# A gated cross-attention and mixture-of-experts block on eight cores: one accumulator for the heads, the mean as a product, two head pairs weighed as one group, and a new order of instructions

## The chip, the cores and the metric

The kernel runs on the 8 cores of one Trainium2 chip. Four sequences of 256 tokens are spread over them, two cores for each sequence, 128 tokens a core; the cores never talk to each other. The metric is the device time of the slowest core, in microseconds (us); less is better. Cores 0 to 3 lie on one die, 4 to 7 on the other.

A core has five engines that run side by side, each through its own list of instructions in order: TensorE (PE, matrix products; its weight loads are shown as PEld), VectorE (DVE), ScalarE (ACT), GpSimd (POOL) and SyncE (SP, which issues the DMAs). They meet only at semaphores.

## The reference, cut to what matters

```python
# per sequence: x [256,128] own tokens, ctx [256,128] context; 8 heads of 64; 8 experts, top 2
ln = layer_norm(layernorm(x))          # "latents"; they give the queries and half of the keys
xn = layer_norm(ctx)                   # the context gives the other half of the keys
q  = ln @ Wq * 64**-0.5
k  = concat(rope(xn @ Wk), ln @ Wk);  v = concat(xn @ Wv, ln @ Wv)      # 512 keys
x1 = x + tanh(g0) * (softmax(q @ k.T) @ v) @ Wo                         # per head, summed over heads
z  = (x1 - mean(x1)) / sqrt(var(x1) + 1e-5)
r  = top-2 of softmax(z @ Wr + br), made to sum to 1
x2 = x1 + tanh(g1) * sum_e r[e] * (relu(z @ W1[e] + b1[e]) @ W2[e] + b2[e])
```

## The kernel before, in words

Each core holds its 128 own tokens as the partition dimension of everything that is per query, and all 512 keys. Values are never projected: the kernel weighs the normed tokens themselves with the probabilities (`weigh_keys`) and applies Wv and Wo of a head afterwards as one 128x128 product (`project_out`, with `w_vo` = Wv·Wo of that head from `value_output_products`).

The steps of attention, by the names that the text uses. Heads come in four pairs p, head h belongs to pair h//2, and a pair shares 128 partitions, 64 for each head.

- `project_context`, `project_latents`, `project_queries`: PE makes keys and queries of a pair (128 rows in the contraction). `rope_products` (DVE) multiplies the context's keys by cosine and sine; POOL (`turn_keys`) shifts the sine part by blocks of 32 partitions and adds it. Pair 0 goes without POOL, with a second set of queries.
- `scores(p)`: two products, one for each head of the pair. Head c has its queries and keys on partitions 64c to 64c+63, so these products have a contraction of 64 rows, half of the array each. `value_output_products` is made of eight such products of 64 rows as well. In the profile they read 64x128, 64x256 or 64x512; all other products read 128x...
- `score_max` (DVE), `softmax_exp` (ACT), then `transpose_probs(h)`: four PE transposes into one PSUM bank; `turned_probs` (ACT) copies the bank to `pt_hi` in the reduced format fp32r, and `turned_probs_lo` (DVE) stores the rest in `pt_lo`.
- `weigh_keys(p)`: for each of four tiles of 128 keys three fp32r products (hi·hi, lo·hi, hi·lo) accumulate in one PSUM bank, for both heads of the pair at once: 12 products of 256 columns for a pair, lines 272 to 274.
- `weighed_keys(h)` (ACT) copies the result out of PSUM to `u_t`, `project_out(h)` (PE, line 344) multiplies it by `w_vo`, and `add_head(h)` (DVE, lines 615 and 619) scales it by the head's 1/sum and adds it to one of two accumulators, `acc_even` or `acc_odd`.

After the last head: the two accumulators and minus the mean are added up in PSUM by three transposing products (lines 455, 457, 459), which give `centred_t`, the centred tokens turned. In the meantime DVE adds the accumulators (line 743) and works out the variance and `z_rstd`, its inverse root. PE starts on the experts with `centred_t` (line 363), spreads `z_rstd` by a product (line 466), and from the fourth expert on uses the finished z. The experts' products (lines 363 and 377) and the sum over experts on DVE (line 807) follow to the end.

There is no scheduler. The order of each engine's list is written out by hand at the end of its block, and so are the banks: each step names one of the eight PSUM banks in a table (`score_banks`, `turn_banks` and so on). A step on a bank that is still being read waits, by a semaphore, for the reader; these waits stand between the calls. `keep_warm` issues small products with no use, before the first data and around the three closing products.

The tail of PE's list for attention is written as

```python
            weigh_keys(3)
            pe.wait_ge(u_ok[5], 1)
            project_out(4)
            project_out(5)
            ...
            project_out(6)
            ...
            project_out(7)
            keep_warm(WARM_NORM)
```

Of the kernel before, what the change touches and what calls it, by code (L numbers as in the profile page):

```python
# [11 lines left out]
P = 128  # L12
# [40 lines left out]
def flamingo_kernel(nc, dims, tokens_in, small_in, rope_in, qk_in, wvo_in, b2_in, w12_in, out):  # L53
# [10 lines left out]
    with ExitStack() as ctx:  # L64
# [48 lines left out]
        pt_hi = sb("pt_hi", [P, NP, KT, 2, P], F32R)  # L113
        pt_lo = sb("pt_lo", [P, NP, KT, 2, P], F32R)
        u_t = sb("u_t", [P, NP, 2, P])

        acc_even = sb("acc_even", [P, D])
        acc_odd = sb("acc_odd", [P, D])
# [5 lines left out]
        z_sums = sb("z_sums", [P, 2])  # L124
        z_neg_mean = sb("z_neg_mean", [P, 1])
# [25 lines left out]
        HIGH_ORDER = (0, 1, 3, 2, 4, 5, 7, 6)  # L151
        banks = [bank(f"bank{n}") for n in range(8)]

        ctx_turn_banks = [banks[7], banks[6]]
        lat_turn_banks = [banks[3], banks[2]]
        key_ctx_banks = [banks[6], banks[0], banks[2], banks[6]]
        key_lat_banks = [banks[3], banks[4], banks[5], banks[1]]
        query_banks = [banks[4], banks[1], banks[7], banks[0]]
        keys_bank = banks[5]
        vo_banks = [banks[1], banks[2]]  # L160
        score_banks = [banks[3], banks[4], banks[0], banks[7], banks[3], banks[7], banks[2], banks[1]]
        turn_banks = [banks[6], banks[4], banks[6], banks[5], banks[5], banks[7], banks[3], banks[5]]
        u_banks = [banks[4], banks[0], banks[7], banks[6]]
        y_banks = [banks[2], banks[3], banks[4], banks[1], banks[7], banks[3], banks[2], banks[4]]

        warm_bank, centred_bank, wide_bank, logit_bank = banks[6], banks[5], banks[7], banks[4]
        up_banks = [banks[6], banks[0], banks[1], banks[2]]
        down_banks = [banks[3], centred_bank, logit_bank]
# [5 lines left out]
        shifted_ok = sem("shifted_ok")  # L174
        turn_added = sem("turn_added")
        ident_ok = sem("ident_ok")
        ld_w12 = [sem(f"ld_w12_{e}") for e in range(E)]
# [26 lines left out]
        sums_ok = sem("sums_ok")  # L204
# [3 lines left out]
        u_mm = [sem(f"u_mm{n}") for n in range(NP)]  # L208
        u_ok = [sem(f"u_ok{n}") for n in range(NH)]
        y_mm = [sem(f"y_mm{n}") for n in range(NH)]  # L210
        even_added, odd_added = sem("even_added"), sem("odd_added")
# [21 lines left out]
        Z_STEPS = 6 + ROOT_STEPS - 1  # L233
# [667 lines left out]
```

## Time and profile before

| | |
|---|---|
| time of the runs | 56.07 us, median of 2 (56.02 and 56.12) |
| the profiled execution | 55.74 us; its slowest core spans 53.9 us |
| cores 0 to 3, span and mean granted PE clock | 53.7, 53.7, 53.2, 53.9 us at 0.85 |
| cores 4 to 7 | 48.4, 48.8, 48.9, 49.8 us at 1.00 |
| busy on the slowest core (3) | PE 50.3 us (94%), PEld 44.2, DVE 32.0, ACT 27.8, POOL 12.4 |
| chain that ended last | PE 94%, DVE 1% |
| DMA | 6.44 MB, nearly all landed by 24 us |

The span runs from a core's first to its last instruction; the time holds 1.8 us more around it. All numbers of the trace below are of core 3 unless another core is named. The granted clock is the share of TensorE's full clock that the chip let through: 1.00 is 2.4 GHz.

### The profile page before, as it was taken

Reading aid. Unit: us, or ns where it says so; the run is one execution under the profiler, and the core shown is the slowest. Engines: PE = TensorE matmul, PEld = TensorE weight load, DVE = VectorE, ACT = ScalarE, POOL = GpSimd, SP = SyncE. Lnnn points to the kernel's source line nnn. Section 1 sums busy time; section 2 is a strip of 40 time slices with the busy share of each in tenths; the row PEclk is TensorE's granted clock in tenths of the full one; section 3 lists DMA queues with packets and bytes.
Section 4 is the critical chain, followed back from the end, with each engine's and each line's share of the span. In section 5 each row is a group of like instructions: output and inputs, shape, how many; then the busy total and the mean of one; then the engine's idle time right before and its main releaser. Section 6 shows DMA issues by size and latency. Waiting matters only on the chain.

```text
span 53.7 us, 1025 instructions; the slowest of 8 cores (48.4 to 53.9 us)
## 1 busy us (share of the span) xinstructions
PE 50.3 (94%) x338; PEld 44.2 (82%) x338; DVE 32.0 (59%) x101; ACT 27.8 (52%) x80; POOL 12.4 (23%) x27
## 2 busy tenths in 40 slices
PE   2999999999999999999999999999999999999920
PEld 1767889876777539999999987999999999999900
DVE  0079355896985799778495088639988420214420
ACT  3713494630799548799833202004999826627000
POOL 4100200688888100000000000000000999300000
PEclk9999999998888888888888888888888888888888
DMA  0464799999999999992000000000000000000001
GB/s 0 132 172 123 181 153 267 272 299 287 311 345 369 299 360 351 332 339 113 27 0 0 0 0 12 0 0 0 0 0 0 0 0 0 0 0 0 0 0 49
DMA packets 2740, 6.44 MB, mean 120 GB/s; under 512 B 432, under 2 KB 1328, under 8 KB 2736
## 3 DMA queue, kind: packets, MB, share of 16 engines
q1 hardware_dynamic: 2736, 6.39, 39.1%
q8 instruction: 2, 0.03, 0.3%
q14 instruction: 2, 0.02, 0.1%
HBM read 6.32 MB, written 0.07 MB: 119 GB/s over the span
## 4 chain that ended last, share of the span: by engine, by line
PE 94%; DVE 1%; issue 0%; POOL 0%; POOLq 0%
PE bank L363 17%; PE bank L377 16%; PE bank L349 11%; PE bank L328 8%; PE bank L308 6%; PE bank L344 4%; PE bank L272 4%; PE bank L284 4%; PE bank L273 4%; PE bank L274 4%; PE bank L279 3%; PE bank L292 2%; PE bank L322 2%; PE bank L312 1%; PE bank L316 1%; PE bank L314 1%
## 5 line engine op out<-in xcount | busy, mean ns | idle before, releaser
L377 PE MATMUL bank<-w,hidden 128*128 128x128 f32 x64 | 9.4, 308 | 0.0
L377 PEld LDWEIGHTS bank<-w,hidden 128*128 128x128 f32 x64 | 9.0, 223 | 0.0
L349 PE MATMUL bank<-warm 128*128 128x256 bf16 x30 | 6.6, 397 | 1.1 <-POOL warm L818 1.1
L508 ACT ACTIVATE probs<-bank,neg_max 128x512 f32<-128x512 f32 x8 | 5.5, 685 | 3.9 <-DVE neg_max L593 3.9
L847 POOL TENSOR_TENSOR b_parts<-b,r_w 128x1024 f32<-128x1024 f32 x1 | 1.9, 1897 | 24.0 <-DVE r_w L798 24.0
L527 ACT ACTIVATE hidden<-bank,small 128x128 f32<-128x128 f32 x20 | 5.7, 365 | 3.1 <-PE bank L377 3.0
L807 DVE SCALAR_TENSOR_TENSOR y_acc<-bank,r_w,y_acc 128x128 f32<-128x128 f32 x7 | 2.5, 351 | 7.0 <-PE bank L377 6.9
L363 PE MATMUL bank<-z_t,w 128*128 128x128 f32 x40 | 6.2, 308 | 0.0
L349 PEld LDWEIGHTS bank<-warm 128*128 128x128 bf16 x30 | 4.1, 140 | 2.5 <-POOL warm L818 1.1
L363 PEld LDWEIGHTS bank<-z_t,w 128*128 128x128 f32 x40 | 5.8, 223 | 0.0
L830 POOL COPY k_shifted<-k_parts 32x256 f32<-32x256 f32 x12 | 4.7, 396 | 4.3 <-DVE k_parts L589 3.7
L604 DVE TENSOR_TENSOR pt_lo<-bank,pt_hi 128x512 fp32r<-128x512 f32 x8 | 5.4, 684 | 0.6 <-ACT pt_hi L513 0.6
L593 DVE TENSOR_REDUCE neg_max<-bank 128x1 f32<-128x512 f32 x8 | 5.2, 683 | 0.8 <-PE bank L316 0.5
L527 ACT ACTIVATE hidden<-up_scaled,small 128x128 f32<-128x128 f32 x12 | 3.7, 386 | 3.6 <-DVE up_scaled L735 3.6
L272 PE MATMUL bank<-pt_hi,keys_hi 128*128 128x256 f32 x16 | 5.3, 329 | 0.0
L328 PEld LDWEIGHTS bank<-ident,probs 128*128 128x128 f32 x32 | 4.2, 156 | 1.1 <-issue 0.9
L513 ACT ACTIVATE pt_hi<-bank 128x512 fp32r<-128x512 f32 x8 | 4.8, 597 | 0.5 <-PE bank L328 0.4
L328 PE MATMUL bank<-ident,probs 128*128 128x128 f32 x32 | 4.9, 307 | 0.0
L273 PE MATMUL bank<-pt_lo,keys_hi 128*128 128x256 f32 x16 | 4.9, 305 | 0.0
L274 PE MATMUL bank<-pt_hi,keys_lo 128*128 128x256 f32 x16 | 4.9, 305 | 0.0
L363 PE MATMUL bank<-centred_t,w 128*128 128x128 f32 x24 | 3.8, 316 | 0.0
L308 PE MATMUL bank<-k_all,queries 64*128 64x512 f32 x12 | 3.6, 715 | 0.0
(111 smaller groups left out, 82.8 us busy)
## 6 DMA issues: line engine op xcount, KB each, us to landing
w<-in_w SPq DMA_DIRECT2D x8, 512.0 KB, 13.2
qk<-in_qk SPq DMA_DIRECT2D x4, 128.0 KB, 4.7
wvo_raw<-in_wvo SPq DMA_DIRECT2D x1, 512.0 KB, 7.0
b<-in_b SPq DMA_DIRECT2D x1, 512.0 KB, 16.1
tokens<-in_tokens SPq DMA_DIRECT2D x2, 128.0 KB, 2.2
rope<-in_rope SPq DMA_DIRECT2D x1, 256.0 KB, 4.4
out_x<-y_acc SPq DMA_DIRECT2D x1, 64.0 KB, 1.6
small<-in_small SPq DMA_DIRECT2D x1, 31.0 KB, 3.1
```

Of the source, the lines that this page charges most:

```text
L272: T.matmul(dst, lhs[0], rhs[0], start=start, stop=False)
L273: T.matmul(dst, lhs[0], rhs[1], start=False, stop=False)
L274: return T.matmul(dst, lhs[1], rhs[0], start=False, stop=stop)
L308: T.matmul(sims[:], queries[rows(c), p + 1, :], k_all[rows(c), p, :], start=True, stop=True).then_inc(sim_ok[p], 1)
L328: last = T.transpose(turn_banks[h][:, tile(kt)], probs[:, h, tile(kt)], ident)
L349: T.matmul(dst[:, tile(0, 2)].rearrange("p (t q) -> p t q", q=P), warm[:], warm[:].rearrange("p (t q) -> p t q", t=1).broadcast_to([P, 2, ...
L363: last = T.matmul(up_banks[e % len(up_banks)][:, tile(t)], w12[:, e, tile(t)], (centred_t if e < EARLY else z_t)[:], start=True, stop=True)
L377: last = T.matmul(down_banks[e % len(down_banks)][:, 0:D], hidden[:, e % HIDDEN, t, :], w12[:, e, H + t * D:H + (t + 1) * D], start=t == 0 ...
L508: A.activation(probs[:, h, :], score_banks[h][:], ACT.Exp, bias=neg_max[:, h:h + 1], accum_out=sums[:, h:h + 1]).then_inc(exp_ok[h], 1)
L527: A.activation(hidden[:, e % HIDDEN, t, :], up_scaled[:, e, t, :] if e < EARLY else up_banks[e % len(up_banks)][:, tile(t)], ACT.Relu, bia ...
L593: V.tensor_reduce(neg_max[:, h:h + 1], score_banks[h][:], AX.X, ALU.max, negate=True).then_inc(max_ok[h], 1)
L604: V.tensor_tensor(pt_lo[:, h // 2, :, h % 2, :], turn_banks[h][:].rearrange("p (k q) -> p k q", k=KT), pt_hi[:, h // 2, :, h % 2, :], ALU. ...
```

## The change

- `pt_hi` and `pt_lo` are laid out with all heads of one key tile side by side, and pairs 0 and 1 are weighed as one group of four heads: 12 products of 512 columns in place of 24 of 256. Pairs 2 and 3 keep 12 products of 256 columns each. `weigh_keys` is split into two halves, so that other work can stand between them.
- One accumulator, `x_acc`, takes all heads in the order 0 to 7; each addition waits for the one before. DVE's sums of the halves (lines 742 and 743) go. The closing products are two: `x_acc` turned, and its row sum `z_sum` against a diagonal of -1/128, `mean_ident`, which POOL makes with two instructions.
- The first rotated pair's addition moves from POOL to DVE (`add_shifted(1)`); POOL shifts pairs 1 and 2 back to back. `query_scale(1)`, `query_scale(3)` and `value_output(0)` move from DVE to ACT. ACT's tanh, with its table load, moves behind the copies of queries and keys.
- Every bank table and the order on PE, ACT and DVE are new.

```diff
-        score_banks = [banks[3], banks[4], banks[0], banks[7], banks[3], banks[7], banks[2], banks[1]]
+        score_banks = [banks[4], banks[0], banks[5], banks[3], banks[2], banks[4], banks[0], banks[6]]
...
+        GROUP = (slice(0, 4), slice(0, 4), slice(4, 6), slice(6, 8))
+        def u_part(h):
+            return u_banks[h // 2][:, tile(h - GROUP[h // 2].start)]
...
-            def weigh_keys(p):
-                pe.wait_ge(keys_lo_ok, 1)
-                for h in (2 * p, 2 * p + 1):
-                    pe.wait_ge(pt_lo_ok[h], 1)
-                for kt in range(KT):
-                    last = three(u_banks[p][:, 0:2 * P], [k[:, kt, :] for k in (keys_hi, keys_lo)],
-                                 [p_t[:, p, kt].rearrange("p h q -> p (h q)") for p_t in (pt_hi, pt_lo)],
+            def weigh_keys(p, half):
+                heads = GROUP[p]
+                if half == 0:
+                    pe.wait_ge(keys_lo_ok, 1)
+                    for h in range(heads.start, heads.stop):
+                        pe.wait_ge(pt_lo_ok[h], 1)
+                for kt in range(half * QT, (half + 1) * QT):
+                    last = three(u_banks[p][:, tile(0, heads.stop - heads.start)], [k[:, kt, :] for k in (keys_hi, keys_lo)],
+                                 [p_t[:, kt, heads].rearrange("p h q -> p (h q)") for p_t in (pt_hi, pt_lo)],
                                  start=kt == 0, stop=kt == KT - 1)
...
-            pe.wait_ge(even_added, NP)
-            T.matmul(centred_bank[:, 0:P], acc_even[:], ident, start=True, stop=False)
-            pe.wait_ge(odd_added, NP)
-            T.matmul(centred_bank[:, 0:P], acc_odd[:], ident, start=False, stop=False)
-            pe.wait_ge(z_step, 1)
-            T.matmul(centred_bank[:, 0:P], z_neg_mean[:].broadcast_to([P, P]), ident, start=False, stop=True).then_inc(centred_tr, 1)
+            pe.wait_ge(mean_ident_ok, 2)
+            pe.wait_ge(head_added, NH)
+            T.matmul(centred_bank[:, 0:P], x_acc[:], ident, start=True, stop=False)
+            T.matmul(centred_bank[:, 0:P], z_sum[:].broadcast_to([P, P]), mean_ident[:], start=False, stop=True).then_inc(centred_tr, 1)
...
-                acc, added = (acc_odd, odd_added) if h % 2 else (acc_even, even_added)
-                if h > 1:
-                    dve.wait_ge(added, h // 2)
...
+                if h:
+                    dve.wait_ge(head_added, h)
+                V.scalar_tensor_tensor(x_acc[:], y_banks[h][:, 0:D], head_scale[:, h:h + 1], x_acc[:] if h else tokens[:, OWN, :], ALU.mult, ALU.add,
+                                       accum_out=z_sum[:] if h == NH - 1 else None).then_inc(head_added, 1)
...
-            dve.wait_ge(even_added, NP)
-            dve.wait_ge(odd_added, NP)
-            step(V.tensor_scalar(z_neg_mean[:], z_sums[:, 0:1], z_sums[:, 1:2], -1.0 / D, ALU.add, ALU.mult))
-            step(V.tensor_tensor(x_acc[:], acc_even[:], acc_odd[:], ALU.add))
-            step.wait()
+            dve.wait_ge(head_added, NH)
             step(V.bn_stats(z_bn6[:], x_acc[:]))
```

How the order moves instructions, at the places that the prediction speaks of. The number at a row's start is the place in the list; consecutive instructions of one kind are one row, with their count.

PE before, from the last projection of the context (line 279) to the first weighing (line 272); 308 and 312 to 316 are the scores, 322 the value-output products, 284 projections of latents, 328 transposed probabilities:

```order
13 L279 MATMUL bank<-keys_t,qk 128x256
14 L312 MATMUL bank<-k_all,queries 128x256 x2
15 L314 MATMUL bank<-k_parts,queries 128x256 x2
16 L316 MATMUL bank<-k_parts,queries 128x256 x2
17 L308 MATMUL bank<-k_all,queries 128x512 x2
18 L322 MATMUL bank<-wvo_raw 128x128 x8
19 L284 MATMUL bank<-keys_t,qk 128x256
20 L328 MATMUL bank<-ident,probs 128x128 x8
21 L284 MATMUL bank<-keys_t,qk 128x256
22 L308 MATMUL bank<-k_all,queries 128x512 x4
23 L328 MATMUL bank<-ident,probs 128x128 x8
24 L272 MATMUL bank<-pt_hi,keys_hi 128x256
```

PE after, the same place; lines 311 and 315 to 319 are the scores, 325 the value-output products, 282 and 287 projections, 331 transposed probabilities, 275 the first weighing:

```order
17 L317 MATMUL bank<-k_parts,queries 128x256 x2
18 L319 MATMUL bank<-k_parts,queries 128x256 x2
19 L311 MATMUL bank<-k_all,queries 128x512 x2
20 L282 MATMUL bank<-keys_t,qk 128x256
21 L287 MATMUL bank<-keys_t,qk 128x256 x2
22 L331 MATMUL bank<-ident,probs 128x128 x8
23 L311 MATMUL bank<-k_all,queries 128x512 x2
24 L331 MATMUL bank<-ident,probs 128x128 x8
25 L325 MATMUL bank<-wvo_raw 128x128 x8
26 L311 MATMUL bank<-k_all,queries 128x512 x2
27 L331 MATMUL bank<-ident,probs 128x128 x4
28 L275 MATMUL bank<-pt_hi,keys_hi 128x512
```

The scores of pairs 2 and 3 stood together and the value-output products behind the scores of pair 1; now the scores of pair 2 stand alone between transposes, and the value-output products stand ahead of the scores of pair 3.

PE before, from the last tile of the last weighing to the closing products; 344 is `project_out`:

```order
74 L272 MATMUL bank<-pt_hi,keys_hi 128x256
75 L273 MATMUL bank<-pt_lo,keys_hi 128x256
76 L274 MATMUL bank<-pt_hi,keys_lo 128x256
77 L344 MATMUL bank<-w_vo,u_t 128x128 x4
78 L349 MATMUL bank<-warm 128x256 x3
79 L455 MATMUL bank<-ident,acc_even 128x128
80 L457 MATMUL bank<-ident,acc_odd 128x128
81 L459 MATMUL bank<-ident,z_neg_mean 128x128
```

PE after, the same place, from the `project_out` of head 4 (line 350); 275 to 277 are the last two tiles of weighing:

```order
62 L350 MATMUL bank<-w_vo,u_t 128x128
63 L275 MATMUL bank<-pt_hi,keys_hi 128x256
64 L276 MATMUL bank<-pt_lo,keys_hi 128x256
65 L277 MATMUL bank<-pt_hi,keys_lo 128x256
66 L275 MATMUL bank<-pt_hi,keys_hi 128x256
67 L276 MATMUL bank<-pt_lo,keys_hi 128x256
68 L277 MATMUL bank<-pt_hi,keys_lo 128x256
69 L350 MATMUL bank<-w_vo,u_t 128x128 x3
70 L355 MATMUL bank<-warm 128x256 x3
71 L458 MATMUL bank<-ident,x_acc 128x128
72 L459 MATMUL bank<-mean_ident,z_sum 128x128
```

Of the four `project_out` behind the last weighing, that of head 4 now stands between its two halves, and three are left behind it.

DVE before, from the last `pt_lo` copies to the statistics of the tokens:

```order
35 L604 TENSOR_TENSOR pt_lo<-bank,pt_hi 128x4x128 x2
36 L619 SCALAR_TENSOR_TENSOR acc_odd<-bank,head_scale,acc_odd 128x128
37 L619 SCALAR_TENSOR_TENSOR acc_even<-bank,head_scale,acc_even 128x128 x2
38 L619 SCALAR_TENSOR_TENSOR acc_odd<-bank,head_scale,acc_odd 128x128
39 L619 SCALAR_TENSOR_TENSOR acc_even,z_sums<-bank,head_scale,acc_even 128x128
40 L619 SCALAR_TENSOR_TENSOR acc_odd,z_sums<-bank,head_scale,acc_odd 128x128
41 L742 TENSOR_SCALAR z_neg_mean<-z_sums 128x1
42 L743 TENSOR_TENSOR x_acc<-acc_even,acc_odd 128x128
43 L745 BN_STATS z_bn<-x_acc 128x6
```

DVE after:

```order
31 L607 TENSOR_TENSOR pt_lo<-bank,pt_hi 128x4x128 x2
32 L614 SCALAR_TENSOR_TENSOR x_acc<-bank,head_scale,x_acc 128x128 x6
33 L614 SCALAR_TENSOR_TENSOR x_acc,z_sum<-bank,head_scale,x_acc 128x128
34 L729 BN_STATS z_bn<-x_acc 128x6
35 L731 BN_AGGR z_mv<-z_bn 128x2
```

The additions of the heads alternated between two accumulators; now each reads what the one before it wrote, and the two instructions between the last addition and the statistics are gone.

## Rows read from the trace of the kernel before

**Rows 1.** Span and mean granted TensorE clock of two cores.

```profile
core 3: 53.9 us, clock 0.852
...
core 7: 49.8 us, clock 1.000
```

**Rows 2.** Stretches of core 3: busy us by engine, granted clock, DMA share.

```profile
15.00:20.00 5.00, 5.00 (x25) 2.80 (x24) 3.95 (x9) 3.71 (x10) 2.31 (x6) 0.81 1.01 334
20.00:25.00 5.00, 5.00 (x39) 5.00 (x39) 4.28 (x9) 4.33 (x13) 0.00 (x0) 0.81 0.94 318
```

**Rows 3.** Chain that ended last, core 3: start us, us, what (x records).

```profile
13.15 1.05 PE bank L308 x4
14.20 1.06 PE bank L322 x16
15.26 0.74 PE bank L284 x2
16.01 1.05 PE bank L328 x8
17.05 0.53 PE bank L284 x2
17.58 2.32 PE bank L308 x8
19.91 1.21 PE bank L328 x8
21.11 0.14 PE bank L272
...
22.72 1.05 PE bank L328 x8
```

**Rows 4.** Timeline of PE on core 7: start us, us, line, operation, records.

```profile
13.94 1.02 PE L308 MATMUL bank<-k_all,queries 64*128 64x512 f32 x4
14.80 1.06 PE L322 MATMUL bank<-wvo_raw 64*128 64x128 f32 x16
```

**Rows 5.** Chain on core 7, start and end of the first weighing.

```profile
21.18 0.12 PE bank L272
...
22.61 0.87 PE bank L328 x8
```

**Rows 6.** Timeline of core 3, end of attention, all engines.

```profile
30.39 0.30 PE L274 MATMUL bank<-pt_hi,keys_lo 128*128 128x256 f32 x1
...
30.73 0.45 ACT L517 ACTIVATE u_t<-bank 128x128 f32<-128x128 f32 x2 [1.42 <-PE bank L274]
31.00 0.35 DVE L619 SCALAR_TENSOR_TENSOR acc_even<-bank,head_scale,acc_even 128x128 f32<-128x128 f32 x1 [1.52 <-PE bank L344]
...
31.72 0.35 DVE L619 SCALAR_TENSOR_TENSOR acc_even<-bank,head_scale,acc_even 128x128 f32<-128x128 f32 x1
...
31.99 0.35 DVE L619 SCALAR_TENSOR_TENSOR acc_odd<-bank,head_scale,acc_odd 128x128 f32<-128x128 f32 x1
...
32.51 0.45 PE L457 MATMUL bank<-ident,acc_odd 128*128 128x128 f32 x2
...
32.90 0.29 DVE L745 BATCH_NORM_STATS2 z_bn<-x_acc 128x6 f32<-128x128 f32 x1
```

**Rows 7.** Timeline of DVE on core 3: last root step, first sums over experts.

```profile
34.40 0.35 DVE L650 SCALAR_TENSOR_TENSOR z_rstd<-z_q,z_rstd 128x1 f32<-128x1 f32 x2
...
41.73 0.35 DVE L807 SCALAR_TENSOR_TENSOR y_acc<-bank,r_w,x_acc 128x128 f32<-128x128 f32 x1
42.19 0.35 DVE L807 SCALAR_TENSOR_TENSOR y_acc<-bank,r_w,y_acc 128x128 f32<-128x128 f32 x1
```

**Rows 8.** Timeline of PE on core 3: the product that spreads z_rstd.

```profile
35.36 0.44 PE L466 MATMUL bank<-ident,z_rstd 128*128 128x128 f32 x2
```

**Rows 9.** Costliest groups, core 3: line, operation, count | busy us, mean ns | idle before.

```profile
L604 DVE TENSOR_TENSOR pt_lo<-bank,pt_hi 128x512 fp32r<-128x512 f32 x8 | 5.4, 686 | 0.6 <-ACT pt_hi L513 0.6
...
L513 ACT ACTIVATE pt_hi<-bank 128x512 fp32r<-128x512 f32 x8 | 4.8, 597 | 0.5 <-PE bank L328 0.4
```

More of the change, by code:

```diff
@@ L112, in flamingo_kernel @@
         tanh_gates = sb("tanh_gates", [P, 2])
-        pt_hi = sb("pt_hi", [P, NP, KT, 2, P], F32R)
-        pt_lo = sb("pt_lo", [P, NP, KT, 2, P], F32R)
+        pt_hi = sb("pt_hi", [P, KT, NH, P], F32R)
+        pt_lo = sb("pt_lo", [P, KT, NH, P], F32R)
         u_t = sb("u_t", [P, NP, 2, P])
-        acc_even = sb("acc_even", [P, D])
-        acc_odd = sb("acc_odd", [P, D])
         x_acc = sb("x_acc", [P, D])
@@ L173, in flamingo_kernel @@
         turned_ok = sem("turned_ok")
-        shifted_ok = sem("shifted_ok")
-        turn_added = sem("turn_added")
+        shifted_ok = {n: sem(f"shifted_ok{n}") for n in range(1, NP)}
+        turn_added = {n: sem(f"turn_added{n}") for n in range(1, NP)}
         ident_ok = sem("ident_ok")
+        mean_ident_ok = sem("mean_ident_ok")
         ld_w12 = [sem(f"ld_w12_{e}") for e in range(E)]
@@ L416, in _ @@
+            pe.wait_ge(q_ok[3], 1)
+            project_context(3)
             project_latents(2)
[L417 to L429 removed]
@@ L430, in _ @@
-            transpose_probs(5)
-            pe.wait_ge(pt_lo_ok[3], 1)
-            transpose_probs(4)
-            project_out(1)
-            weigh_keys(1)
-            pe.wait_ge(pt_lo_ok[4], 1)
+            project_latents(3)
+            transpose_probs(1)
+            transpose_probs(0)
+            scores(2)
+            transpose_probs(3)
+            transpose_probs(2)
+            pe.wait_ge(rope_ok[3], 1)
+            pe.wait_ge(pt_lo_ok[1], 1)
+            value_output_products()
+            pe.wait_ge(pt_lo_ok[0], 1)
@@ L436, in _ @@
+            scores(3)
+            transpose_probs(5)
+            weigh_keys(0, 0)
+            pe.wait_ge(vo_ok[1], 1)
+            transpose_probs(4)
+            weigh_keys(0, 1)
+            pe.wait_ge(vo_ok[0], 1)
             transpose_probs(7)
-            pe.wait_ge(odd_added, 1)
             transpose_probs(6)
+            project_out(2)
             project_out(0)
             project_out(3)
-            weigh_keys(2)
-            project_out(2)
-            weigh_keys(3)
-            pe.wait_ge(u_ok[5], 1)
+            weigh_keys(2, 0)
@@ L512, in turned_probs @@
                 act.wait_ge(trp_ok[h], 1)
[L513 removed]
+                A.activation(pt_hi[:, :, h, :], turn_banks[h][:].rearrange("p (k q) -> p k q", k=KT), ACT.Copy).then_inc(pt_hi_ok, 1)
             def weighed_keys(h):
[L516 to L517 removed]
+                act.wait_ge(u_mm[GROUP[h // 2].start // 2], 1)
+                A.activation(u_t[:, h // 2, h % 2], u_part(h), ACT.Copy).then_inc(u_ok[h], 1)
             def relu(e):
```

198 lines of the change are left out of this document (90 added, 108 removed).

## The prediction

> **What bounds the kernel now.** I read the cores first. Core 3 is the slowest at 53.9 us with a mean granted clock of 0.852, core 7 needs 49.8 us at 1.000 [rows 1], so the time is made on the die whose TensorE is held back, and core 3 is the core to sum on. The stretches of core 3 [rows 2] show PE busy all 5.00 of 5.00 us at a clock of 0.81, while DVE and ACT, the next in line, have 0.7 to 1.3 us free in each 5. The chain of waits says the same: piece after piece of it is PE following PE [rows 3]. So a microsecond of PE's own time is a microsecond of the result, and an instruction on DVE, ACT or POOL costs only where PE stands still for it.
>
> Next I ask what PE's microseconds are. At 0.81 a pair of 512-column scores takes 1.05 us, that is 0.263 us for each of its four records, and eight transposes take 1.05 [rows 3]. With those prices at hand some pieces are too long, and always the first of a kind: the projection of 256 columns takes 0.74 behind the value-output products but 0.53 behind transposes; four scores take 2.32 where twice 1.05 is 2.10; the transposes behind them take 1.21 where 1.05 is usual [rows 3]. Each of these stands where PE goes from products with 64 rows of contraction (scores, value-output products) to products with 128, or back. Within a kind (scores, then value-output products, 1.05 and 1.06) nothing is lost. So entering a block of half-row products costs 0.22 us, leaving one 0.16 to 0.21: **0.38 to 0.43 us for a block**. The trace names no waiting partner at these places, which is why I take it as a property of the switch and not as a late operand.
>
> The Trainium skill, "TensorEngine Tiling (Array Packing)", section "Key Properties", says that a change of the tiling mode drains TensorE. It speaks against this change: by that rule every extra block of half-row products pays again, and the sum below is +0.80; were the lost times ordinary waits, it would be +0.40 or less. The trace agrees with the rule by its three long pieces of 0.74, 2.32 and 1.21.
>
> **The change, part by part.** The sum is made on the profiled execution (core 3, 53.9 us span, 55.74 us time).
>
> *One more block of half-row products.* Before there are two blocks: scores 0, scores 1, value-output; then scores 2 and 3. After there are three: scores 0 and 1; scores 2 alone; value-output and scores 3. The work inside is the same. Cost: one entry and one exit, 0.22 + 0.18 = **+0.40 us**. Bounds: 0.38 to 0.43 by the rows; 0 if the lost time were in fact a wait for an operand that the new order has ready earlier (then up to 0.6 us of the old losses would go as well, a gain). I take 0.40, since the three places agree whatever the operand.
>
> *Pairs 0 and 1 as one group of 512 columns.* 24 products of 256 columns become 12 of 512. On core 3 the twelve products of the first weighing take (22.72 - 21.11)/12 = 0.134 us each [rows 3], and a record of 512 columns takes 0.263. So 12 x (2 x 0.134 - 0.263) = **-0.06 us**. At the full clock there is more to gain: (22.61 - 21.18)/12 = 0.119 us for 256 columns [rows 5] against (14.80 - 13.94)/4 = 0.215 for 512 [rows 4], 12 x 0.023 = -0.28 us, and that is my lower bound; the upper one is 0. Half of the weight loads go too, but at 0.134 a product is already as long as its columns: 256 x 0.263/512 = 0.132. Splitting the group for transposes of heads 4 and 5 costs nothing; the pieces on either side of transposes are of normal length.
>
> The Trainium skill, "TensorE: Matmul & The Clock Gate", section "Back-to-back issue gap", gives about 131 ns for each product of 512 columns in a sustained stream of load and product. The scores' records say 215 and 263 ns, and the sum would differ by 1.6 us; it has a place among the rivals.
>
> *The `project_out` of head 4 moves ahead of the last half of weighing.* This is the least visible piece. When the last weighing ends (30.39 + 0.30 = 30.69), ACT needs to copy heads 6 and 7 out of PSUM (30.73, two in 0.45) before PE can load them; DVE starts the additions of heads 4, 6, 7 at 31.00, 31.72, 31.99 [rows 6]. So y of head 6 is ready 0.98 us behind the weighing, and this is set by the copy and the load, not by the products of heads 4 and 5, which fit in that time (2 x 0.267; they free DVE for 31.00 and 31.27). Before, both were free of cost there. Now only head 5 stands in this gap and head 4 lengthens the stretch ahead of it, by half of the 0.53 us that a product of 256 columns takes [rows 3]. **+0.27 us**, bounds 0 (if the new place happened to cover something) and 0.32 (its operand arrives 0.49 behind the weighing of pair 2 by the pattern of [rows 6], and the half weighing that covers it lasts 0.80, so it is in time, if not by much).
>
> *One accumulator.* Before, the additions of heads 6 and 7 started 0.27 us apart though each takes 0.35 [rows 6]; they do not depend on each other and overlap in the pipe. An addition that needs the one before starts 0.46 us behind it, as the first two sums over experts show: 41.73, then 42.19 [rows 7]. Head 7's y comes 0.27 us behind head 6's, so the last addition now starts 0.46 - 0.27 = **+0.19 us** later. Bounds 0.08 (if the step is only the 0.35 of the addition itself) and 0.19. The earlier additions have room.
>
> *Two closing products for three, and no separate mean.* The product of `acc_even` stood in the wait for head 7 and cost nothing, so nothing is won by its going. Behind the last addition PE had two products to do, `acc_odd` (started 32.51, 0.17 behind the end of the addition at 32.34 [rows 6]) and the mean, and it has two now. The mean was ready while `acc_odd` ran. **0**. Bounds -0.27 to 0.
>
> *Statistics without lines 742 and 743.* `bn_stats` started at 32.90, 0.56 us behind the addition [rows 6]; now it can start about 0.11 behind. `z_rstd` is 0.45 us earlier relative to it. But it was complete at 34.75 [rows 7] and PE came to its product at 35.36 [rows 8]: 0.6 us of slack. **0.** What would be late next is PE itself.
>
> *Moves between DVE, ACT and POOL.* The copies of queries 1 and 3 and of one half of `w_vo` go to ACT, the first rotated addition to DVE, the tanh with its table load behind the copies. In all ACT gets about 1.2 us more between 9 and 22 us, which is hidden as long as PE never waits. I laid the new order out on core 3's prices: PE has something ready at each place. The place with least room is in the rivals. **0.** Bounds 0 to 0.4. Ahead of the scores the work is only permuted; the projection of context 3 moves behind the drop of the clock and scores 0 before it, one for the other.
>
> Sum: 0.40 - 0.06 + 0.27 + 0.19 = **+0.80 us**. Everything from the closing products to the end is PE work in the same order, so it moves as one piece. The profiled execution would take 56.5 us with a span of 54.7. The median of the runs is 0.33 above the profiled one, so the forecast for it is 56.07 + 0.80 = **56.9**; I take 56.8, since more of the bounds lie below than above. That is +1.4%, inside the 2% that a measurement of this kernel tells from no change.
>
> **The rivals.**
>
> *The losses were waits, or the gaps are refilled.* If half-row blocks are free and the group gains as at the full clock, the sum is 0.80 - 0.40 - 0.22 = +0.18: 56.25 us. If the waits of before go too, about 55.7. For: each of the three places has an operand from another engine ahead of it. Against: on PE nothing is named as released by it. Chance 0.15.
>
> *512 columns for the price of 256.* If the stream of wider products is bound by something else than columns, 12 x 0.134 = 1.6 us goes: 0.80 - 1.60 = -0.8, 55.3 us. Against: the scores at 0.263 per record. Chance 0.03. The page on TensorE named above would give this result.
>
> *The clock.* All of this is at 0.81. If the chip grants the full clock, the slowest core is of core 7's kind: 49.8 + 1.84 = 51.6, and with 0.7 us for the same terms 52.3. Nothing in the edit asks for it, but the other die had it with the same program [rows 1]. Chance 0.10, and the only way to more than 2% faster.
>
> *A new wait on the other side.* The last weighing waits for `pt_lo` of head 6. Behind the end of the transposes of head 6, PE has 3 x 0.267 + 0.80 + 0.27 + 0.80 = 2.67 us of work before it. Meanwhile DVE adds head 0 first, whose y comes 0.53 behind the transposes (0.05 to start, 0.35), then the two `pt_lo` copies at 0.60 to 0.68 each [rows 9]: 0.58 + 0.35 + 1.3 = 2.2. The room is 0.45 us. ACT's copies of 0.60 [rows 9] for heads 7 and 6 with one `u_t` between them end at about 1.0 and fit. If DVE or ACT runs 0.8 us behind my layout, the wait is 0.35 and the result 57.2; 1.1 us behind gives 57.5, 2.6% slower. It decides from 0.45 us on. For: ACT carries 1.2 us more than before. Chance 0.16 for this or a like wait on the way.
>
> **How the numbers follow.** The forecast has 0.56, and 56.8 is its value. Its own bounds are 56.4 to 57.1. With the refill (56.25 or less) and part of the slower case the range is 55.7 to 57.5; outside are the clock, the cheap 512 and the far end of the slow side. Faster by over 2% (below 54.95): 0.11. Slower by over 2% (above 57.19): 0.17. Within: 0.72.
>
> **What would show it.** In the profile after: the first product behind each of six switches 0.16 to 0.22 longer than its kind, at scores 2 alone above all; 0.26 us for each fp32r product of 512 columns; about 1.0 us between the end of the last weighing and the addition of head 6, with one idle stretch of some 0.4 us on PE in it; the last two additions 0.46 apart; the product of `z_rstd` not waiting. It is wrong if PE shows other waits between 12 and 31 us, if the granted clock differs, or if a switch costs nothing.

## The result and the profile after

| | before | after |
|---|---|---|
| median (lowest to highest, runs) | 55.81 us (55.43 to 56.12, 10) | 51.76 us (50.99 to 52.62, 11) |
| ratio | | 0.9195, 95% interval 0.9124 to 0.9265 |
| profiled execution, span of the slowest core | 55.74, 53.9 us | 51.77, 49.7 us |

The forecast was 56.8 us, in a range of 55.7 to 57.5. The time is 4.05 us below before, outside the range. The cores of the profiled execution of after, with their span and mean granted clock, answer to [rows 1]:

```profile
core 3: 48.6 us, clock 1.000
...
core 5: 49.7 us, clock 0.999
...
core 7: 48.3 us, clock 1.000
```

No core is at 0.85 any more. In [rows 1], core 7 of the kernel before had the clock of 1.00 and took 49.8 us, about what the slowest core takes now. Stretches of core 5 (busy us by engine, granted clock, DMA share), the answer to [rows 2]:

```profile
15.00:20.00 5.00, 5.00 (x43) 3.36 (x41) 5.00 (x12) 4.78 (x13) 2.80 (x7) 1.00 1.02 333
20.00:25.00 5.00, 5.00 (x31) 4.06 (x30) 3.41 (x9) 4.69 (x14) 0.00 (x0) 1.00 0.89 318
```

PE is as full as before, but its clock stands at 1.00 where it stood at 0.81. The chain on core 5 (start us, us, what), to be laid beside [rows 3] and [rows 5]:

```profile
15.48 0.87 PE bank L331 x8
16.35 1.06 PE bank L311 x4
17.41 1.03 PE bank L331 x8
18.44 1.09 PE bank L325 x16
19.53 0.86 PE bank L311 x4
...
20.98 0.23 PE bank L275
```

The steps of the forecast are all there, priced at the full clock: four scores alone cost 1.06 behind transposes and 0.86 behind other half-row products (entry 0.20), eight transposes 1.03 behind scores and 0.87 otherwise (exit 0.16). So the extra work has come, and it is outweighed by a clock that the profiled execution of before had on one die only. The questions for the runs: is the sum right at one clock, and did the edit give the clock?

### The profile page after: what moved, and what is told of

Same layout as the page of the kernel before. It is cut to its first block, busy times and chain, and to the rows that moved or that the text cites. A ratio compares the mean times of both kernels' runs of the same rounds, so it can differ in the third digit from the quotient of the medians.

```text
span 49.0 us, 993 instructions; the slowest of 8 cores (48.3 to 49.7 us)
## 1 busy us (share of the span) xinstructions
PE 44.5 (91%) x324; PEld 37.1 (76%) x324; DVE 30.7 (63%) x96; ACT 28.6 (58%) x83; POOL 12.3 (25%) x28
## 4 chain that ended last, share of the span: by engine, by line
PE 77%; DMA 10%; SPq 2%; DVE 2%; issue 1%; ACT 1%; DVEq 0%
PE bank L369 15%; PE bank L383 15%; DMA qk<-in_qk 10%; PE bank L331 8%; PE bank L311 6%; PE bank L282 4%; PE bank L275 4%; PE bank L277 4%; PE bank L276 4%; PE bank L287 4%; PE bank L350 3%; PE bank L295 2%; PE bank L325 2%; DVE x_acc L614 1%; PE bank L315 1%
## 5 line engine op out<-in xcount | busy, mean ns | idle before, releaser
L383 PE MATMUL bank<-w,hidden 128*128 128x128 f32 x64 | 8.0, 275 | 0.0
L383 PEld LDWEIGHTS bank<-w,hidden 128*128 128x128 f32 x64 | 7.5, 192 | 0.0
L355 PE MATMUL bank<-warm 128*128 128x256 bf16 x30 | 5.5, 344 | 1.1 <-POOL warm L802 1.1
L369 PE MATMUL bank<-z_t,w 128*128 128x128 f32 x40 | 5.3, 275 | 0.0
L369 PEld LDWEIGHTS bank<-z_t,w 128*128 128x128 f32 x40 | 4.9, 192 | 0.0
L275 PE MATMUL bank<-pt_hi,keys_hi 128*128 128x256 f32 (+1 forms) x12 | 4.3, 362 | 0.0
L592 DVE TENSOR_TENSOR k_parts<-bank,rope 128x512 f32<-128x512 f32 x4 | 2.7, 686 | 2.1 <-PE bank L282 2.1
L277 PE MATMUL bank<-pt_hi,keys_lo 128*128 128x256 f32 (+1 forms) x12 | 3.8, 320 | 0.0
L276 PE MATMUL bank<-pt_lo,keys_hi 128*128 128x256 f32 (+1 forms) x12 | 3.8, 318 | 0.0
L517 ACT ACTIVATE u_t<-bank 128x128 f32<-128x128 f32 x8 | 1.8, 280 | 3.2 <-PE bank L277 3.2
## 6 DMA issues: line engine op xcount, KB each, us to landing
w<-in_w SPq DMA_DIRECT2D x8, 512.0 KB, 11.7
```

Of the source, the lines that this page charges most:

```text
L275: T.matmul(dst, lhs[0], rhs[0], start=start, stop=False)
L276: T.matmul(dst, lhs[0], rhs[1], start=False, stop=False)
L277: return T.matmul(dst, lhs[1], rhs[0], start=False, stop=stop)
L355: T.matmul(dst[:, tile(0, 2)].rearrange("p (t q) -> p t q", q=P), warm[:], warm[:].rearrange("p (t q) -> p t q", t=1).broadcast_to([P, 2, ...
L369: last = T.matmul(up_banks[e % len(up_banks)][:, tile(t)], w12[:, e, tile(t)], (centred_t if e < EARLY else z_t)[:], start=True, stop=True)
L383: last = T.matmul(down_banks[e % len(down_banks)][:, 0:D], hidden[:, e % HIDDEN, t, :], w12[:, e, H + t * D:H + (t + 1) * D], start=t == 0 ...
```

## The experiments

Each table row below is one kernel's runs beside those of the kernel before on the same chip. Cores lose the clock in pairs (0 and 1, 2 and 3, 4 and 5, 6 and 7), so "fallen" counts pairs of cores with a mean clock near 0.85 over all its executions (0.81 from the fall on, 1.00 before it). The time of a run is that of the slowest core, and one fallen pair sets it.

| | fallen pairs | times, us |
|---|---|---|
| before, chip I | 54 of 60 | 55.79 (11 runs), 55.75 (4) |
| before, chip II | 9 of 20 | 55.58 (5) |
| before, chip III | 26 of 44 | 55.69 (11), one of them 50.5 with no pair fallen |
| before, chip IV | 26 of 44 | 55.56 (11) |
| before, first measurement | not recorded, 2 of 4 in the profiled execution | 55.81 (10), none under 55.43 |
| after, first measurement | 0 of 48 | 51.77 (12) |
| after, chip III | 7 of 28 | two at 51.66 and 51.98 with no pair fallen; five at 56.37 to 56.91 |
| after, chip IV | 4 of 28 | three at 51.8 to 51.99; four at 56.33 to 56.66 |

**1. The tanh, both ways (chip I).** The edit moved ACT's tanh with its table load, so that fell under suspicion first.

```diff
 (before)                         (after, the other way round)
-            gates_tanh()         +            gates_tanh()
             ...                               ...
+            gates_tanh()         -            gates_tanh()
```

> The kernel before, with ScalarE's tanh and its 1.28 us table load moved behind the copies of queries and keys, as in the changed kernel. If the early start of ScalarE's copies is what keeps the granted clock at 1.00, the die that fell to 0.81 stays at 1.00 and the time is 51 to 52 us. If the clock falls for another reason (TensorE's own order, the weighing, what follows), it still falls at 11.5 to 12 us and the time is 55.4 to 56.1 us.

> The changed kernel, with the tanh and its table load back at the head of ScalarE's list. By the theory of the early copies one die falls to 0.81 again and the time is above 55 us. By any other it stays at 1.00 and the time within 0.5 us of 51.8: TensorE waits for the first scaled queries 0.1 to 0.4 us at most.

The first gave 55.75 us, ratio 0.9970 (0.9927 to 1.0013), 35 of 36 pairs fallen: nothing. The second gave 56.72 us against 55.79, ratio 1.0148 (1.0037 to 1.0260), with 10 of 12 pairs fallen. For a while this looked like the proof that the tanh holds the clock; experiment 5 took that back. It is worth more as the changed kernel seen at the clock of 0.81. The chain of its core 3 (span 54.7 us, clock 0.853):

```profile
13.57 0.74 PE bank L282 x2
...
16.42 1.27 PE bank L311 x4
17.69 1.21 PE bank L331 x8
18.89 1.29 PE bank L325 x16
20.18 1.05 PE bank L311 x4
21.23 0.68 PE bank L331 x4
21.91 0.27 PE bank L275
...
23.49 0.53 PE bank L331 x4
...
31.29 0.02 issue
...
32.30 0.36 DVE x_acc L614
...
32.79 0.37 DVE x_acc L614 x2
...
33.29 0.52 PE bank L458 x2
...
36.74 2.79 PE bank L369 x20
```

Against the scores' 1.05 and the transposes' 1.05 this shows each new block of half-row products entered at 0.22 to 0.24 and left at 0.15 to 0.16. Six products of 512 columns take 1.58 us (21.91 to 23.49). The last weighing ends at 31.29, where [rows 6] has 30.69: +0.60. Its last two additions start 0.49 apart, the closing product starts at 33.29 against 32.51: +0.78. The span is 54.7 against 53.9: **+0.8 us, the sum of the forecast**, and it was built up in the places that the forecast named. Over all cores at this clock the medians are 54.6 us (20 cores) against 53.7 (78), +0.9.

**2. The order of products ahead of the scores, alone (chip I).** PE's list up to `scores(1)` in the changed kernel's order. DVE's product of context 3, which needs that projection, moves behind three maxima; all else is as before.

```diff
+            project_context(1)
             project_queries(1)
-            project_context(1)
+            keys_to_tokens(1)
             project_latents(0)
+            project_queries(2)
+            project_context(2)
             pe.wait_ge(q_ok[0], 1)
             project_latents(1)
-            keys_to_tokens(1)
-            project_context(2)
-            project_queries(2)
...
-            pe.wait_ge(rope_ok[0], 1)
-            project_context(3)
             scores(0) ... scores(1)
+            pe.wait_ge(rope_ok[0], 1)
+            project_context(3)
...
-            rope_products(3)   # DVE
             score_max(0) ... score_max(3)
+            rope_products(3)   # DVE
```

> The kernel before, with TensorE's order up to the scores of pair 1 as in the changed kernel: the projection of context 3 behind the scores instead of ahead, the rest of the projections permuted; one more block of half-row products results. If the stretch of projections ahead of the first scores is what makes the clock fall, it stays at 1.00 and the time is 51 to 52.5 us. If not, 55.8 plus 0.4 for the extra block, about 56.2 us.

Four runs: 51.62 and 51.78 us with no pair fallen, 56.84 and 57.13 with one; 2 of 16 pairs, on the chip where the kernel before had 54 of 60. The ratio of the two runs at the full clock to the runs of before, which all had fallen pairs, is 0.9246 (0.9133 to 0.9359). So the gain comes without the accumulator, the group of 512 columns, the closing products or the late tanh. In this kernel PE also stands still ahead of the scores, for 0.7 us on most cores (0.38 to 0.73), until ACT has copied the latents' keys. On core 3:

```profile
10.82 0.70 PE L312 MATMUL bank<-k_all,queries 64*128 64x256 f32 x4 [0.72 <-ACT k_all L491]
```

That pause could be the cause, so one was made by a wait in the kernel before, at two places:

```diff
+            pe.wait_ge(turn_added, 1)     # ahead of scores(0)
```

> The kernel before, with one more wait: TensorE waits ahead of the first scores for GpSimd's first rotated keys, about 1 us, at 11.4 to 12.4 us of the span. If the fall of the clock comes from a long stretch of TensorE without a pause on all cores of a die, this pause prevents it, and the time is about 51.5 + 1 = 52.5 us. If the fall comes from something else, the time is 55.8 + 1 = 56.8 us, and the fall sits at the same place or later.

```diff
+            pe.wait_ge(rope_ok[2], 1)     # ahead of project_queries(3)
```

> The kernel before with a pause of TensorE about 0.8 us long ahead of the projection of queries 3, at 10.3 us of the span, about 0.6 us earlier than the pause that did not help. If the clock falls for what TensorE did up to 11 us, an earlier pause keeps it at 1.00: time about 52 us. If pauses do not matter, 56.6 us.

57.51 us (ratio 1.0281, 1.0158 to 1.0404) and 56.73 (1.0186, 1.0147 to 1.0225), each with 11 of 12 pairs fallen. PE is idle for 0.63 to 1.14 us in the first, until 11.7 to 12.7 us, and for 0.61 us in the second, until 10.5 to 11.2 us. In the old order, a pause at these places buys no clock and costs its own time and more. In the first, on seven of the eight cores, the clock even falls while PE stands still. Core 5 (the second number is PE's busy time, the third from the end the granted clock):

```profile
11.40:11.60 0.20, 0.16 (x1) 0.00 (x0) 0.20 (x2) 0.00 (x0) 0.20 (x1) 1.00 1.00 410
11.60:11.80 0.20, 0.00 (x0) 0.00 (x0) 0.20 (x1) 0.00 (x0) 0.17 (x1) 0.81 0.89 287
```

**3. The place of the projection of context 3 (chip I).** In the kernel before moved behind `scores(1)` (with DVE's product of context 3 behind three maxima), with and without the late tanh; in the changed kernel moved back ahead of the scores.

```diff
-            pe.wait_ge(rope_ok[0], 1)
-            project_context(3)
             scores(0) ... scores(1)
+            pe.wait_ge(rope_ok[0], 1)
+            project_context(3)
```

> The kernel before with one projection moved: context 3 behind the scores of pair 1 instead of ahead of the scores of pair 0, and the product with cosine and sine behind three maxima on VectorE; nothing else. It makes one more block of half-row products. If it is this projection ahead of the scores (0.43 us more of full-row products in the first stretch) that lets the clock fall, the clock stays at 1.00 and the time is about 51.8 us. If it takes the late tanh as well, the clock falls in most pairs of cores and the time is 55.8 + 0.4 = 56.2 us.

> The same move of the projection of context 3, and in addition the tanh with its table load behind the copies of queries and keys. If the two together are what separates the two kernels, the clock stays at 1.00 in all cores and all runs and the time is about 51.8 us. If the banks, GpSimd's order or the rest of the change are needed too, the clock falls and the time is 56.2 us.

> The changed kernel with the projection of context 3 back ahead of the scores of pair 0 (the queries of pair 3 in another bank, so that no wait is added). If the place of this projection decides, the clock falls to 0.81 and the time is 56.3 to 56.9 us. If the late tanh alone protects this kernel, the clock stays at 1.00 and the time is 51.8 us.

56.54 us (ratio 1.0194, 1.0056 to 1.0332; 12 of 12 fallen), 56.57 (11 of 12) and 57.26 (1.0248, 1.0167 to 1.0330; 11 of 12). None of them kept the clock. The first one is one more block of half-row products, and lets the term be read by itself; its chain on core 3:

```profile
11.84 1.34 PE bank L308 x4
13.18 0.74 PE bank L279 x2
13.93 1.29 PE bank L322 x16
```

Entry 0.23 at L322 (1.29 for the 1.06 of [rows 3]) and exit 0.21 at L279 (0.74 for 0.53), together 0.44 beside the forecast 0.40. The median is 0.79 us above before, that of the cores at the clock of 0.81 is 54.25 us against 53.6. The rest is in the first row: `scores(1)`, reached earlier now, takes 1.34 where 1.05 was usual [rows 3], on all eight cores. Its loads start 0.11 to 0.12 us behind the end of POOL's addition of the rotated keys, on all eight again. On core 3:

```profile
10.97 0.73 POOL L832 TENSOR_TENSOR k_all<-k_parts,k_shifted 128x256 f32<-128x256 f32 x1
11.81 0.37 PEld L308 LDWEIGHTS bank<-k_all,queries 64*128 64x128 f32 x4 [0.48 <-DVE queries L628]
```

The profile names DVE's copy of queries, but that had ended at 11.31. So PE waited for POOL here, and 0.29 for the wait and 0.44 for the block make up most of the 0.79.

**4. Parts of the changed kernel undone (chip II).** `query_scale(1)` and `(3)` back on DVE; `add_shifted(1)` back on POOL; the first projections in the old order; pairs 0 and 1 weighed apart, with 24 products of 256 columns.

```diff
-            query_scale(1)   # ACT        -            add_shifted(1)   # DVE
-            query_scale(3)                +            add_shifted(1)   # POOL
+            query_scale(1)   # DVE
+            query_scale(3)                -GROUP = (slice(0, 4), slice(0, 4), ...
...                                        +GROUP = (slice(0, 2), slice(2, 4), ...
```

> The changed kernel with the scaled copies of queries 1 and 3 back on VectorE. If the late tanh and the late projection of context 3 are all it takes, the clock stays at 1.00 and the time is 51.5 to 52.2 us. If this part of the edit is needed for the clock too, it falls to 0.81 and the time is 56.5 us or more.

> The changed kernel with the first rotated addition back on GpSimd and its order of shifts as before. TensorE then waits for the scores of pair 1 up to 0.4 us. If GpSimd's order has no part in the clock, it stays at 1.00 and the time is 51.8 to 52.4 us; if it has, 56.5 us or more.

> The changed kernel with the order of the projections as before, except context 3, which stays behind the scores. If the inner order of the projections has no part in the clock, 1.00 and 51.8 us; if it has (it is what the kernel before with context 3 and tanh late still lacked), 0.81 and 56.5 us or more.

> The changed kernel with pairs 0 and 1 weighed apart, 24 products of 256 columns in place of 12 of 512, in one bank, the transposes of head 4 between them. If the clock depends only on what happens before 12 us of the span, it stays at 1.00; the time then is 51.8 plus 24 x 0.119 - 12 x 0.23, 0.1 us more. If the wider products are what keeps the clock up (half the weight loads), it falls and the time is over 56 us.

Medians 56.80, 56.69, 57.31 and 56.28 us with 7 of 20, 6 of 20, 6 of 20 and 3 of 16 pairs fallen, against 9 of 20 for the kernel before: no part stands out. The changed kernel itself was not run on this chip, so these counts tell nothing of a part's share in the clock. Where no pair had fallen, single runs gave 52.09 (second), 52.89 (third) and 52.13 us (fourth). The last kernel prices the group at the full clock. Its chain on core 3, then that of the changed kernel (the control of experiment 5):

```profile
20.47 0.12 PE bank L275
...
21.89 0.44 PE bank L331 x4
```

```profile
20.29 0.23 PE bank L275
...
21.68 0.44 PE bank L331 x4
```

Twelve products of 256 columns take 1.42 us, six of 512 take 1.39. The whole group wins 0.06 us, at this clock too.

**5. The control (chip III).** The changed kernel itself, unchanged; the early tanh and the early context 3 once more; and `project_out(4)` back behind the last weighing.

```diff
             weigh_keys(3, 0)
-            project_out(4)
             weigh_keys(3, 1)
+            project_out(4)
```

> The changed kernel itself, unchanged, as the control of this chip. If it holds the full clock by its own order, no pair of cores falls in any run and the time is 51 to 52.6 us, as in its 12 runs so far. If it only makes the fall less likely, some runs have a pair at 0.81 and take 56 to 57 us, where the others take 51.8.

> The changed kernel with the tanh and its table load early, a second time, beside the control. If the early table load makes the fall more likely, more pairs of cores fall than in the control (10 of 12 the first time), and the median is 56 to 57 us. If it was the chip, the counts are alike.

> The changed kernel with the projection of context 3 ahead of the first scores, a second time, beside the control. If its place matters, more pairs fall than in the control (11 of 12 the first time), median 56.5 to 57.5 us. If it was the chip, the counts are alike.

> The changed kernel with project_out of head 4 back behind the last weighing, one line moved. By the prediction's third term it is 0.21 us faster than the control at the full clock (0.27 at 0.81); by the rival, that it covered something where it stands, no difference or slower. The clock should behave as in the control, since nothing ahead of 28 us changes.

The control fell: 56.57 us in the median of 7, **above** the 55.69 of the kernel before, with 51.66 and 51.98 in the two runs in which no pair had fallen. The others have medians of 56.48, 54.36 and 52.26 us, and these differ mainly by how many of their runs were free of fallen pairs (2 of 6, 3 of 6, 5 of 8). Their times by clock are alike: 51.65, 52.03 and 51.81 us without a fallen pair, 56.70, 56.47 and 56.74 with one. In pairs, 6 of 24, 4 of 24 and 4 of 32 fell, beside the control's 7 of 28. So on this chip neither the tanh nor context 3 shows a part in it. On chip I the same two edits had 21 of 24 pairs fallen, and the changed kernel was not run there beside them. One execution of the second shows both kinds side by side, its cores:

```profile
core 0: 54.1 us, clock 0.853
core 1: 54.6 us, clock 0.853
...
core 5: 49.7 us, clock 1.000
core 6: 54.6 us, clock 0.854
core 7: 54.3 us, clock 0.855
```

and two of them at the moment of the fall, core 0 first, then core 1 (busy us by engine, granted clock):

```profile
11.40:11.60 0.20, 0.20 (x4) 0.02 (x1) 0.06 (x1) 0.00 (x0) 0.20 (x1) 0.96 0.74 246
11.60:11.80 0.20, 0.20 (x4) 0.20 (x4) 0.00 (x0) 0.00 (x0) 0.14 (x2) 0.81 0.73 164
```

```profile
11.60:11.80 0.20, 0.20 (x6) 0.18 (x4) 0.20 (x1) 0.00 (x0) 0.14 (x2) 0.97 1.11 287
11.80:12.00 0.20, 0.20 (x6) 0.12 (x2) 0.17 (x1) 0.00 (x0) 0.20 (x1) 0.81 0.89 246
```

PE was busy all the time ahead of it on both, as it was on core 3, which kept its clock. The fall is worth 5.6 us of the changed kernel's span: 54.6 against 49.0, the medians of its cores with and without it.

The last of the four gives back nothing. Its chain on core 3 at the full clock, then the changed kernel's:

```profile
27.12 0.12 PE bank L276
...
28.42 0.24 PE bank L350 x2
...
28.68 0.36 DVE x_acc L614
...
29.16 0.36 DVE x_acc L614
...
29.65 0.36 DVE x_acc L614
...
30.13 0.37 DVE x_acc L614 x2
...
30.64 0.46 PE bank L458 x2
```

```profile
27.03 0.12 PE bank L276
...
28.44 0.13 PE bank L277
...
29.52 0.36 DVE x_acc L614
...
30.01 0.37 DVE x_acc L614 x2
...
30.51 0.46 PE bank L458 x2
```

The two cores did not start this stretch at the same time, so it is counted from the second product of the last weighing (L276). With `project_out(4)` behind, the weighing ends 1.30 us later instead of 1.54, 0.24 us earlier. But then four additions in a row, 0.48 apart, set the end (DVE, not PE), and the closing product comes after 3.52 us instead of 3.48, 0.04 later; all eight cores of both profiles say the same. With one accumulator the early `project_out(4)` costs nothing that putting it back would return; its 0.27 us and the accumulator's 0.19 are not two prices that one could refund singly.

**6. The order of products once more, beside the changed kernel (chip IV).** The first kernel of experiment 2 and the changed one, in turn on one chip.

> The kernel before with the changed kernel's order of products up to scores 1, once more, beside the changed kernel itself. The kernel before and the changed one end at about 50.5 and 51.8 us when all eight cores keep the clock of 1.00, and at 55.7 and 56.6 us when any pair of cores goes to 0.81. Theory A (the edit's new order of products ahead of the scores makes a fall of the clock rarer): pairs at 0.81 in under half the share of the kernel before's runs on the same chip, as in its first turn (2 of 16 against 39 of 44), some runs near 51.7. Rival B (the count is the chip's and the moment's, not the order's): the same share as the kernel before. Rival C (it is the pause of 0.95 us on PE ahead of the scores): a share well below the changed kernel's too, which has no such pause.

> The changed kernel, nothing changed, as the partner of the run beside it. Whatever the count of fallen pairs: runs with all cores at 1.00 at 51.4 to 52.2 us, runs with a pair at 0.81 at 56.4 to 56.9 us. Theory A: a share of pairs at 0.81 of about half the kernel before's or less, like the other order-only kernel's. Rival B: the same share as the kernel before. A share of zero pairs in every run, as in its first measurement, would say that the chip of this call is of another kind for this kernel.

The order alone: 51.46 us in the median of 6 against 55.56, four runs at 51.26 to 51.51 without a fallen pair, two at 56.73 and 56.77; 2 of 24 pairs. The changed kernel: 56.33 us in the median of 7, 4 of 28 pairs. The kernel before: 26 of 44 pairs, not one of 11 runs free of them. Theory A of that expectation holds and B falls. C is left open. Here 2 of 24 and 4 of 28 are too near each other, and the changed kernel has no such pause; but on chip I the kernel with the pause (0.4 to 0.7 us, not the 0.95 of the expectation) had 2 of 16 pairs fallen, where the two near-copies of the changed kernel, without it, had 21 of 24.

**What all runs say together.** Of the 42 recorded runs of the kernel before on chips I to IV, one was free of fallen pairs; of the 26 of the changed kernel, 17 (12 of 12, 2 of 7, 3 of 7); of the 10 with the order alone, 6. On the two chips where both were run side by side it is 1 of 22 against 5 of 14, and 52 of 88 pairs against 11 of 56. There the edit makes the fall rarer. It doesn't prevent it, and on chip I two kernels with nearly the changed kernel's order (1. and 3. above) lost 21 of 24 pairs. If pairs fell independently, shares of 0.59 and 0.20 would leave an estimated 3% of the runs of before and 42% of those of the changed kernel free: 0.6 of 22 and 5.8 of 14, near the 1 and 5 counted. The 12 free runs of 12 in the first measurement don't fit that share; why that measurement was kinder is open.

## Why the prediction was wrong

**The step that failed** is the one on the clock: "Nothing in the edit asks for it, but the other die had it with the same program", with a chance of 0.10 and 52.3 us. I summed on core 3 at 0.81 and took for granted that some core would always be there. What the runs showed in its place: the fall comes to each pair of cores by itself, anew in each execution, the new order of products made it rarer on chips III and IV, and a kernel whose share of fallen pairs drops from 6 in 10 to 2 in 10 gets runs in which all four pairs are free. What the rival describes is what happened, the clock, though without a reason in the edit for it. Its 52.3 was 0.5 us high: it took 50.5 for the slowest span, where 49.7 was measured, and 1.84 around it, where 2.07 was. The row for it was there: [rows 1] shows one program at both clocks, 4.1 us apart. That is five times my whole sum, and such a row deserved more than 0.10 when the edit rewrites everything that PE does ahead of the fall.

The other steps, at the clock for which they were written (the early-tanh kernel above against the rows of before):

- *One more block of half-row products*, +0.40: right. 0.22 to 0.24 in, 0.15 to 0.21 out, also at the full clock (0.20 and 0.16). The Trainium skill, "TensorEngine Tiling (Array Packing)", section "Key Properties", says that a change of the tiling mode drains TensorE; the six switches agree with it.
- *The group of 512 columns*, -0.06: right, 12 products in 3.16 us against 24 x 0.134 = 3.21. My lower bound of -0.28 for the full clock was not: 0.23 us for each record, not 0.215, and experiment 4 measured -0.06 there as well. The 0.215 is what the scores take, then and now; it did not carry over to these products. The Trainium skill, "TensorE: Matmul & The Clock Gate", section "Back-to-back issue gap", has about 131 ns for a product of 512 columns in a sustained stream of load and product; for these in fp32r 230 ns were measured at the full clock, 263 at 0.81, and the measurement decides.
- *`project_out(4)` ahead*, +0.27: right as a move of the weighing's end (+0.60 = 0.40 - 0.06 + 0.27 to 0.01), wrong as a price of its own, as the run with it put back showed (the weighing 0.24 earlier, the closing product 0.04 later).
- *One accumulator*, +0.19: right. The closing product starts 2.00 us behind the weighing, before 1.82; the additions are 0.49 apart, 0.46 forecast.
- *Closing products, statistics*, 0: right. From the closing product to the block L369 x20 the kernel needs 3.45 us, before 3.43.
- *A new wait on `pt_lo` of head 6*, room 0.45 us: no wait at 0.81, but one at the full clock, where DVE is no faster and PE is. On core 5 of the changed kernel PE's next load comes 0.23 us behind the end of DVE's copy, and so it does, within 0.01, on cores 0 to 4 and 6:

```profile
25.83 1.28 DVE L607 TENSOR_TENSOR pt_lo<-bank,pt_hi 128x512 fp32r<-128x512 f32 x2
...
27.01 0.19 PEld L277 LDWEIGHTS bank<-pt_hi,keys_lo 128*128 128x128 f32 x1
27.34 0.19 PEld L275 LDWEIGHTS bank<-pt_hi,keys_hi 128*128 128x128 f32 x1
```

  The loads of this stretch follow each other by 0.12 us, this one by 0.33: 0.2 us lost.

At equal clock the changed kernel is thus the slower one, in all that was run: 56.57 against 55.69 and 56.33 against 55.56 us in the medians that fallen pairs set (+0.8 to +0.9), where 56.8 was forecast against 56.07. The sum was right at its clock, but the 51.76 us of the first measurement came from the other clock. Without a fallen pair the median is 51.8 us in 17 runs against the one run of 50.5. That difference of 1.3 rests on a single run; the spans of single cores at the full clock are 49.0 against 48.4 us (medians of 186 and 106 cores).

**What stays open** is what in the order of products makes the fall rarer. The place of context 3, the tanh and a pause were each tried alone, and none did it. Not tried were the kernel before with the new order but without its pause, and the changed kernel itself on chip I; whether order and pause work together there is not shown. A candidate for a version better than both is the order of the second experiment with the waits that it leaves on PE removed: it had the lowest median of the three on chip IV, and kept the two accumulators. That was not built.

## What to carry to other kernels

Before summing terms, look whether one program shows cores at two clocks; if so, the clock is a term, it is larger than most edits, and the forecast needs both sums and a chance for each. Compare kernels by cores at the same clock, and run the changed kernel again on another chip as a control before believing any explanation of a jump: here the control fell by itself and took two explanations with it on that chip. In a chain of dependent additions, a move that looks like a cost (one product ahead of its turn) can be nearly free: put back, it made the chain of additions the limit and returned nothing.

## What the runs showed of the hardware

- The granted clock fell from 1.00 (2.4 GHz) to 0.81, which is neither the full level nor the half one of 1.2 GHz, in pairs of neighbouring cores, both within 0.2 us or so of each other, at 11 to 12.5 us of the span in nearly all profiles (one pair at 15.6 to 15.8), and stayed there to the end. PE had been busy before it on cores that fell and on one that did not (experiment 5), and idle at the moment of the fall in the kernel with a pause (experiment 2). Which pairs fell changed from one execution to the next, and the share depended on the chip (54 of 60 for the kernel before on one, 9 of 20 on another).
- A fallen pair costs about 5.2 us of 48.4 with this work (53.6 against 48.4 for the kernel before).
- A switch of PE between 64-row and 128-row products costs 0.15 to 0.24 us at either clock (full clock: 0.20 to 0.23 in, 0.15 to 0.20 out; at 0.81: 0.22 to 0.24 in, 0.15 to 0.21 out).
- Dependent additions of 128x128 out of PSUM on DVE follow each other by 0.48 to 0.49 us (experiments 1 and 5), independent ones by 0.27 [rows 6].
